# A two-layer attention and mixture-of-experts kernel: the work ahead of the first attention step divided anew among the engines

## The diff under test

Only the stage ahead of the first attention step is touched, apart from merged semaphores.

- ScalarE squares units 1, 3, 5, 6 and 7 of batch 0; GpSimd squares 0, 2 and 4. The squares go to eight places of their own in the halves of qT and kT that batch 1 uses later.
- VectorE, not GpSimd, runs the three Newton rounds for batch 0, and does so ahead of the statistics of tiles 16 to 31.
- The variances of tiles 4 to 15 are finished before the sums of batch 0, with their Newton rounds on GpSimd.
- The second layernorm of token groups 1, 2, 3, 6 and 7 runs on ScalarE; groups 0, 4 and 5 stay on VectorE.
- Of the weights for k and v, GpSimd scales those for k and VectorE those for v. The transfers of the weights are split, the constants other than the identity matrix come behind them, ScalarE runs one small copy at its start, and VectorE empties the bank of the first tokens.
- The order of the ring has qk 5 to 7 ahead of units 4 to 7 of batch 1, and the tokens, logits and first scores stand elsewhere among them.

```diff
 
 RING_FIRST = [("unit", u, 0) for u in range(NU)] + [("qk", 0, 0)] + \
-             [use for i in range(1, 8) for use in (("qk", i, 0), ("unit", i - 1, 1))] + [("unit", 7, 1)]
+             [use for i in range(1, 5) for use in (("qk", i, 0), ("unit", i - 1, 1))] + \
+             [("qk", i, 0) for i in range(5, 8)] + [("unit", i, 1) for i in range(4, 8)]
 RING_START = len(RING_FIRST)
 RING_STEP = len(step_order(0))
 RING_AT = {}
...
+        FIRST_SQ = [qkT[:, 1].rearrange("p c n -> p (c n)")[:, 512 * i:512 * i + 512] for qkT in (qT, kT) for i in range(4)]
+        XN2_DVE, XN2_ACT = (0, 4, 5), (1, 2, 3, 6, 7)
+        SQ_POOL, SQ_ACT = (0, 2, 4), (1, 3, 5, 6, 7)
...
-            sp.dma_start(const[:, :], a["const"]).then_inc(S["const_in"], 16)
+            sp.dma_start(ident, a["const"][:, C_ID:C_ID + P]).then_inc(S["ident_in"], 16)
             sp.dma_start(wqkv[:, 0:H * DH], a["L0_attn_w_q"]).then_inc(S["wq_in"], 16)
-            sp.dma_start(wqkv[:, H * DH:3 * H * DH], a["L0_attn_w_kv"]).then_inc(S["wkv_in"], 16)
+            sp.dma_start(wqkv[:, H * DH:2 * H * DH], a["L0_attn_w_kv"][:, 0:H * DH]).then_inc(S["wk_in"], 16)
+            sp.dma_start(wqkv[:, 2 * H * DH:3 * H * DH], a["L0_attn_w_kv"][:, H * DH:2 * H * DH]).then_inc(S["wv_in"], 16)
+            sp.dma_start(const[:, C_ID + P:C_END], a["const"][:, C_ID + P:C_END]).then_inc(S["const_in"], 16)
             sp.dma_start(nkp, a["nkp"]).then_inc(S["nkp_in"], 16)
...
-            def normalise(a_):
+            def normalise(a_, newton=True):
 
                 pool.wait_ge(S["seed_done"], a_ + 1)
                 y, n = rn[:, :, :].rearrange("p t n -> p (t n)"), 0
                 x = xh[:, :, :].rearrange("p t n -> p (t n)")
-                for _ in range(3):
+                if not newton:
+                    pool.wait_ge(S["newton"], (a_ + 1) * 12)
+                for _ in range(3 if newton else 0):
                     for out, i0, i1, op in ((nw1, y, y, ALU.mult), (nw2, nw1, x, ALU.mult),
                                             (nw1, nw2, c15, ALU.add), (y, y, nw1, ALU.mult)):
...
-            pool.wait_ge(S["wkv_in"], 16)
-            for k in range(2, 6):
+            pool.wait_ge(S["wk_in"], 16)
+            for k in range(2, 4):
                 w = wqkv[:, 512 * k:512 * k + 512]
-                pool.tensor_tensor(w, w, gamma0.to_broadcast([P, 512]), ALU.mult).then_inc(S["wkv_scaled"], 1)
-            squares(0, lambda i: ring_use(-1, ("unit", i, 0)))
-            normalise(0)
+                pool.tensor_tensor(w, w, gamma0.to_broadcast([P, 512]), ALU.mult).then_inc(S["wk_scaled"], 1)
+            for i in SQ_POOL:
+                t, k = UNITS[i]
+                pool.wait_ge(S["ring_evac"], ring_use(-1, ("unit", i, 0)) + 1)
+                r = raw[:, t, 512 * k:512 * k + 512]
+                pool.tensor_tensor(FIRST_SQ[i], r, r, ALU.mult).then_inc(S["sq_done"], 1)
+
+            pool.wait_ge(S["late_seeds"], 1)
+            y, x = RSTD2[:, :, 4:16], T4[:, :, 4:16]
+            w1, w2, w3 = (m[:, 0:24].rearrange("p (k i) -> p k i", k=2) for m in (nw1, nw2, c15))
+            for n in range(3):
+                pool.tensor_tensor(w1, y, y, ALU.mult).then_inc(S["late_roots"], 1)
+                pool.wait_ge(S["late_roots"], 4 * n + 1)
+                pool.tensor_tensor(w2, w1, x, ALU.mult).then_inc(S["late_roots"], 1)
+                pool.wait_ge(S["late_roots"], 4 * n + 2)
+                pool.tensor_tensor(w1, w2, w3, ALU.add).then_inc(S["late_roots"], 1)
+                pool.wait_ge(S["late_roots"], 4 * n + 3)
+                pool.tensor_tensor(y, y, w1, ALU.mult).then_inc(S["late_roots"], 1)
+                if n < 2:
+                    pool.wait_ge(S["late_roots"], 4 * n + 4)
+            normalise(0, newton=False)
             squares(1, lambda i: ring_use(-1, ("unit", i, 1)))
 
             def scale_out(b, p):
...
             def tokens(g):
-                pe.wait_ge(S["xn2_ready"], 4 * g + 4)
+                if g in XN2_DVE:
+                    pe.wait_ge(S["xn2_ready"], 4 * XN2_DVE.index(g) + 4)
+                else:
+                    pe.wait_ge(S["xn2_late"], 4 * XN2_ACT.index(g) + 4)
                 if g >= 2:
...
             pe.wait_ge(S["tok2_evac"], 1)
             for use in RING_FIRST:
                 if use[0] == "unit" and use[2] == 0 and use[1] < 4 or use[1:] in ((8, 0), (9, 0)):
                     k = UNITS[use[1]][1]
-                    pe.wait_ge(S["wq_scaled" if k < 2 else "wkv_scaled"], k % 2 + 1 if k < 2 else k - 1)
+                    pe.wait_ge(S[("wq_scaled", "wk_scaled", "wv_scaled")[k // 2]], k % 2 + 1)
                 if use == ("qk", 0, 0):
                     nulls()
                 ring_in(use, ring_bank(-1, use), -1, use[2])
                 if use[0] == "unit" and use[2] == 1:
 
                     u = use[1]
-                    if u == NQ - 1:
-                        pe.wait_ge(S["ring_evac"], ring_use(-1, ("qk", NQ - 1, 0)) + 1)
-                        scores(0, 0)
                     if u == 0:
                         logits(0)
-                    if u >= 2:
-                        tokens(u - 1)
-                    if u >= 3:
-                        logits(u - 2)
+                    if u == 1:
+                        tokens(1)
+                    if u == 2:
+                        logits(1)
+                        tokens(2)
+                    if u == 3:
+                        logits(2)
+                        tokens(3)
                     if u == 4:
+                        logits(3)
+                        tokens(4)
+                    if u == 5:
                         null_keys()
-                    if u == 5:
+                        tokens(5)
+                        logits(4)
+                    if u == 6:
                         null_weights()
-                    if u == 6:
-                        pe.wait_ge(S["wn_evac"], 1)
+                        tokens(6)
+                        logits(5)
+                    if u == 7:
+                        pe.wait_ge(S["null_evac"], 3)
                         null_scores(0)
             tokens(7)
             logits(6)
+            pe.wait_ge(S["ring_evac"], ring_use(-1, ("qk", NQ - 1, 0)) + 1)
+            scores(0, 0)
             logits(7)
             step(0, 0, 0, before=False)
...
 
+            act.wait_ge(S["ones_ready"], 1)
+            act.activation(small[:, 5:6], ones[:, 0:1], ACT.Copy)
             act.wait_ge(S["gamma_in"], 16)
             act.wait_ge(S["wq_in"], 16)
             for k in range(2):
@@ -1710,10 +1752,13 @@
 
             def tokens_out(g):
                 act.wait_ge(S["tok2_T"], g + 1)
-                dst = RA[:, 512 * g:512 * g + 512] if g else xa[:, :, :].rearrange("p i n -> p (i n)")
-                act.activation(dst, TBANK[g % 2][:, :], ACT.Copy).then_inc(S["tok2_evac"], 1)
-
-            tokens_out(0)
+                act.activation(RA[:, 512 * g:512 * g + 512], TBANK[g % 2][:, :], ACT.Copy).then_inc(S["tok2_evac"], 1)
+
+            def second_norm_late(g):
+                act.wait_ge(S["stats_ready"], 2 if g < 4 else 3)
+                for i in range(4 * g, 4 * g + 4):
+                    act.activation(XN2[i], RS_[:, i], ACT.Identity, bias=NMR2[:, 1, i:i + 1], scale=RSTD2[:, 1, i:i + 1])\
+                       .then_inc(S["xn2_late"], 1)
 
...
             for use in RING_FIRST:
-                if use == ("unit", 4, 0):
-                    first_norm(act, 0, 4, 1)
                 if use == ("qk", 0, 0):
-                    act.wait_ge(S["wqT_full"], 1)
+                    act.wait_ge(S["null_full"], 2)
                     for o in range(2):
                         ins = act.activation(wqT[:, 4 * o:4 * o + 4], SBANK[o][:, :].rearrange("p (c n) -> p c n", c=4),
                                              ACT.Copy)
                     ins.then_inc(S["wqT_evac"], 1)
                     act.wait_ge(S["scale_ready"], 1)
                 ring_out(use, ring_use(-1, use), ring_bank(-1, use), use[2])
-                if use[0] == "unit" and use[2] == 1 and use[1] >= 2:
-                    tokens_out(use[1] - 1)
+                if use == ("unit", NU - 1, 0):
+                    first_norm(act, 0, 4, 1)
+                if use[0] == "unit" and use[2] == 0 and use[1] in SQ_ACT:
+                    t, k = UNITS[use[1]]
+                    act.wait_ge(S["ring_evac"], ring_use(-1, use) + 1)
+                    act.activation(FIRST_SQ[use[1]], raw[:, t, 512 * k:512 * k + 512], ACT.Square).then_inc(S["sq_act"], 1)
+                if use == ("qk", 0, 0):
+                    second_norm_late(1)
+                if use in (("unit", 0, 1), ("unit", 1, 1)):
+                    second_norm_late(use[1] + 2)
+                if use in (("unit", 4, 1), ("unit", 5, 1)):
+                    second_norm_late(use[1] + 2)
+                if use[0] == "unit" and use[2] == 1 and 1 <= use[1] <= 6:
+                    tokens_out(use[1])
...
```

(145 more changed lines are left out.)

10 lines of the change are left out of this document (5 added, 5 removed).

## What the kernel has to compute

```python
def layer0(x):                      # (16, 256, 128), float32
    xn = layernorm(x)
    # attention: a second layernorm, 16 heads of 64, two null keys, cosine scores, ALiBi
    y = layernorm(xn) * gamma
    q, (k, v) = y @ w_q, split(y @ w_kv)
    q = q / norm(q, per head) * q_scale
    k = k / norm(k, per head) * k_scale
    s = softmax(8 * q @ k.T + alibi, causal) @ v @ w_out
    # experts: top-1 of 8 by the logits of xn
    top1 = argmax(xn @ gate_W + gate_b)
    f = gelu(xn @ W1[top1] + b1[top1]) @ W2[top1] + b2[top1]
    return x + s * silu(f)
```

## The kernel as it stood

| what | before |
|---|---|
| median time of 3 runs (lowest to highest) | 1042.24 us (1041.38 to 1045.62) |
| the profiled execution: its time, its span | 1041.04 us, 1039.2 us |
| busy share of the span: TensorE, VectorE, ScalarE, GpSimd | 93%, 67%, 61%, 63% |
| 20 to 30 us: busy us of TensorE, VectorE, ScalarE, GpSimd | 8.68, 9.31, 5.23, 6.61 |
| 30 to 40 us: the same | 4.52, 9.48, 1.87, 9.14 |
| 40 to 50 us: the same | 9.68, 9.70, 6.42, 5.66 |
| granted TensorE clock in these three stretches | 1.00, 0.66, 1.00 |

### Its profile

One profiled execution on the slowest core, in us unless ns is written; L12 is line 12 of the kernel. 1 busy time (PEld: TensorE's weight loads), 2 busy tenths in 40 slices (PEclk: granted clock), 3 DMA queues, 4 the chain that ended last, 5 costly groups with the idle time before them and its releaser, 6 DMA issues.

```text
span 1039.2 us, 21426 instructions
## 1 busy us (share of the span) xinstructions
PE 963.4 (93%) x6330; PEld 694.0 (67%) x6330; DVE 693.6 (67%) x2589; ACT 631.3 (61%) x1945; POOL 650.6 (63%) x803
## 2 busy tenths in 40 slices
PE   5799999999989979999999999999998999999965
PEld 2565565666658976666665665565666888999965
DVE  5988977876763335867768768677885474345634
ACT  4468776676755557677676775766765564443442
POOL 4664778888874544667766678778746651555540
PEclk9899999999989999999999999999999999999997
DMA  9300220212257782033032030331231134788759
GB/s 294 82 7 6 42 65 28 63 44 53 62 147 192 218 231 69 17 65 81 6 66 60 12 71 26 74 70 38 55 81 52 33 96 139 227 232 236 216 176 243
DMA packets 95443, 103.19 MB, mean 99 GB/s; under 512 B 10095, under 2 KB 83030, under 8 KB 95088
## 3 DMA queue, kind: packets, MB, share of 16 engines
q1 hardware_dynamic: 88752, 89.36, 33.6%
q0 software_dynamic: 6592, 12.65, 3.5%
HBM read 77.54 MB, written 23.50 MB: 97 GB/s over the span
## 4 chain that ended last, share of the span: by engine, by line
PE 48%; DVE 19%; POOL 9%; issue 8%; ACT 7%; DMA 5%; SPq 3%; POOLq 0%; DVEq 0%; ACTq 0%
PE bank L1346 8%; PE bank L823 7%; PE bank L834 7%; PE bank L1375 6%; DVE arena L2031 5%; PE bank L1402 5%; ACT arena L1758 4%; PE bank L1390 4%; PE bank L1365 3%; PE bank L1425 3%; DVE arena L2040 3%; POOL arena L1130 2%; POOL expert_rows L655 2%; POOL arena L1169 2%; DVE arena L1931 2%
## 5 line engine op out<-in xcount | busy, mean ns | idle before, releaser
L1758 ACT ACTIVATE arena<-arena 128x128 f32<-128x128 f32 (+1 forms) x512 | 226.9, 446 | 92.7 <-DVE arena L2031 92.4
L2031 DVE CUSTOM_DVE_ANT_0 arena<-bank,arena 128x128 f32<-128x128 f32 (+1 forms) x512 | 183.0, 413 | 105.9 <-PE bank L1375 102.6
L1346 PE MATMUL bank<-arena 128*128 128x512 f32 x384 | 209.9, 633 | 5.8 <-ACT arena L1747 3.0
L1130 POOL TENSOR_TENSOR arena<-arena 128x512 f32<-128x512 f32 x128 | 133.1, 1043 | 115.7 <-ACT arena L1734 99.9
L2040 DVE COPY arena<-bank 128x384 f32<-128x384 f32 x256 | 130.0, 549 | 19.1 <-PE bank L1390 18.7
L1145 POOL TENSOR_TENSOR arena<-arena 128x512 f32<-128x512 f32 x128 | 129.9, 1051 | 1.3
L1734 ACT ACTIVATE arena<-bank 128x512 f32<-128x512 f32 x192 | 112.7, 587 | 26.7 <-PE bank L1346 26.3
L1390 PEld LDWEIGHTS bank<-const,arena 128*128 128x128 f32 x768 | 91.2, 142 | 55.6 <-issue 55.1
L784 POOL DMA_INDIRECT expert_out<-arena x71 | 71.2, 1003 | 88.0 <-DVE arena L923 41.3
L1375 PE MATMUL bank<-arena 64*128 64x128 f32 (+1 forms) x1024 | 118.5, 350 | 2.2 <-DVE arena L2031 1.6
L1402 PE MATMUL bank<-arena 128*64 128x256 f32 (+1 forms) x1024 | 111.5, 339 | 5.4 <-DVE arena L2040 5.1
(11 more groups left out here) (304 smaller groups left out, 1645.7 us busy)
## 6 DMA issues: line engine op xcount, KB each, us to landing
arena<-in_wp SPq DMA_DIRECT2D x40, 514.0 KB, 3.6
arena<-recip_rows SPq DMA_DIRECT2D x30, 512.0 KB, 6.3
XN<-in_wp SPq DMA_DIRECT2D x24, 514.0 KB, 3.5
arena<-expert_rows SPq DMA_DIRECT2D x46, 129.0 KB, 3.0
arena<-in_b SPq DMA_DIRECT2D x64, 64.0 KB, 3.7
arena<-expert_out SPq DMA_DIRECT2D x16, 256.0 KB, 5.0
expert_out<-fill SPq DMA_DIRECT2D x11, 338.6 KB, 7.9
expert_rows<-fill SPq DMA_DIRECT2D x1, 2644.5 KB, 21.2
```

Of the source, the lines that this page charges most:

```text
L1130: pool.tensor_tensor(sq[:, i % 2], r, r, ALU.mult).then_inc(S["sq_done"], 1)
L1346: mm = pe.matmul(RING[bnk][:, :], xa[:, p, t * P:(t + 1) * P], wqkv[:, 512 * k:512 * k + 512], start=True, stop=True)
L1758: ins = act.activation(w, w, ACT.Exp, bias=nm[:, p, 16 * t + h:16 * t + h + 1], scale=-1.0, accum_out=den[:, p, 16 * t + h:16 * t + h + 1])
L2031: ins = v.tensor_tensor_reduce(out=SPb[:, c % 2, 384 * k + P * t:384 * k + P * t + n], in0=SBANK[k][:, P * t:P * t + n], in1=alibi[:, h, N ...
```

## Measured

New time over old: 0.9957, so close to no change.

| what | before | after |
|---|---|---|
| median of 13 runs each | 1042.97 us | 1039.12 us |
| ratio after to before, 95% interval | | 0.9957 [0.9939, 0.9975] |
| time and span of the profiled execution | 1041.04, 1039.2 us | 1042.83, 1041.0 us |
| mean granted TensorE clock of that execution | 0.984 | 0.981 |

The change makes the kernel faster by 0.43%: 4.5 us of 1043, with the interval from 2.6 to 6.4 us. The profiled execution after happens to be the longest of its kernel's twelve, 1.8 us longer than the profiled one of before, which is a short one of its kernel. So the two traces can't be subtracted to get the gain; they show by which steps it comes and goes.

What follows compares the result with a forecast made beforehand. TensorE, idle 6.66 us for GpSimd's first product and then almost without a gap, was taken to bound the rest of the stage. 7.3 + 1.5 - 1.5 = 7.3 us, so 1042.2 - 7.3 = 1035.0 us, range 1031.5 to 1039.5.

Steps and rivals of the forecast that it cites:

- The outcome held likeliest: Whole kernel: faster by over 0.5%, chance 0.75; within 0.5% had 0.23 and slower 0.02.
- The start of the products on GpSimd: Ahead of batch 0's first row maxima: GpSimd starts multiplying q and k near 27 us instead of 34.29, 7.3 us earlier.
- The slow start of TensorE behind its idle time: First transposes after TensorE's 6.66 us wait: the idle time goes nearly whole and the slow start with it, about 1.5 us more.
- ScalarE's norms in groups of four tiles between the evacuations of the ring: Second norm, 20 tiles moved from VectorE: pieces of 1.64 us between evacuations of the two-bank ring cost 1.5 us.
- The rival of the prediction: Statistics of tiles 16 to 31 come late, ScalarE's groups wait, some 3 us left, 1039 us; within 0.5% had chance 0.23.

## Afterwards

### Why the prediction was nearly right, and what it left out

The prediction was a gain of 7.3 us, to 1035.0 us, by an earlier start of GpSimd's q and k products. Measured are 4.5 us (ratio 0.9957, interval 0.9939 to 0.9975; medians 1042.97 and 1039.12 us). Direction and mechanism were right and the time lies in the range, 0.4 us from its upper end; the size was too large by some 3 us. The outcome held likeliest, faster by over 0.5% (0.75), isn't the one measured: 0.43%, with an interval on both sides of 0.5%.

**The main cause of the gain.** TensorE waited for GpSimd's products of batch 0, and they start at 28.23 us instead of 34.29, since the squares and the Newton rounds ahead of them were given to ScalarE and VectorE. With the changed kernel held back at this one place, so that the products started at 32.69 us, the time was 1047.25 us, a ratio of 1.0031 [1.0004, 1.0057] to the kernel before: the gain was gone. The changed kernel with only a wait near its start, which let the products begin at 26.97 us, ran beside this one and took 1042.67 us, so 5.7 us of later start cost 4.6 us. With the squares and rounds put back on GpSimd, and all else of the change kept, the products started at 32.99 us and the ratio was 1.0032 [1.001, 1.0055]. The rest of the change (norms on ScalarE, ring order, split transfers), taken together, showed no gain by itself.

**Step by step.**

- *The start of the products on GpSimd, predicted 7.3 us earlier: 6.1 us.* The missing 1.2 us come from the first microseconds. The weights of k now land sooner, and GpSimd scales them from 8.33 us on, just while VectorE normalises the first four tiles; those took 2.58 us instead of 1.12, and TensorE's first unit moved from 11.46 to 12.49 us. With GpSimd made to wait for these tiles they took 1.12 us again, the first unit came at 11.04 and the products at 26.97 us, just the predicted 27. TensorE's transposes then began at 28.15 us, 7.3 us earlier than before. In the changed kernel they began at 29.54 us, right behind TensorE's own earlier work: there it no longer waited for GpSimd, and 5.9 us is what reached TensorE. The collision was not the same in every execution: in the traces of five kernels that start alike, GpSimd began at 8.43, 8.76, 8.79, 9.12 and 9.16 us, and the tiles took 2.58, 1.84, 1.85, 1.11 and 1.11 us.
- *The slow start of TensorE behind its idle time, predicted 1.5 us back: up to 2.2 us.* Before, TensorE worked at half clock from 35.48 to 40.0 us, behind its idle time; afterwards this was gone, and the clock was 1.00 until 51.8 us. Of 4.5 us of work at half clock about half is won.
- *ScalarE's norms in groups of four tiles between the evacuations of the ring, predicted 1.5 us lost: 2.4 us.* From 29.54 to 51.84 us TensorE was idle for 2.69 us; before, from 35.48 to 61.58 us, for 0.32 us. The 1.5 us had been set without a working. No run took the groups away, so this is read from the trace alone. Most lies ahead of 42 us, where the chain of waits (start us, us, what) runs through the three groups:

```profile
30.82 0.57 ACT arena L1792
31.40 1.52 ACT arena L1760 x4
32.92 0.58 ACT arena L1792
33.49 0.49 ACT arena L1779
33.98 1.53 ACT arena L1760 x4
35.51 0.48 ACT arena L1794
35.99 0.49 ACT arena L1779
36.48 1.53 ACT arena L1760 x4
38.01 0.49 ACT RA L1755
```

  Here ScalarE (L1760 is the norm) is the bound and not TensorE: two banks give less slack than 1.5 us behind each of these three groups. The last two groups, at 46.14 and 48.63 us, cost nothing: TensorE has no idle time there.
- *The step that was missing: the clock after the start.* The sum took it for granted that TensorE, once busy, stays at full clock. In the profiled execution it ran at half clock (1.2 GHz of 2.4) from 51.8 to 68.9 us. Up to the first row maxima of the attention scores that is 9.57 us at half, 4.8 us of work, and it brings their start back to 61.41 us, where it had been at 61.58.

The terms close for this pair of traces: 5.9 us earlier start of TensorE, plus 2.2, minus 2.4 more idle time (2.69 against 0.32), minus 4.8, gives 0.9 us, against 0.2 us seen at the row maxima; work that moved across this mark with the new order, the first scores among it, may account for the rest, which wasn't followed up. The stretches in the windows view (us of TensorE's work behind the length, the granted clock third from the end), the changed kernel first, then the kernel before:

```profile
29.54:42.00 12.46, 10.16 (x62) 6.97 (x61) 11.91 (x50) 11.41 (x25) 8.74 (x9) 1.00 0.46 99
42.00:51.84 9.84, 9.45 (x66) 7.24 (x66) 7.24 (x30) 7.93 (x18) 4.56 (x5) 1.00 0.00 0
51.84:61.41 9.57, 9.57 (x43) 7.86 (x42) 3.39 (x12) 1.79 (x3) 2.23 (x5) 0.50 0.05 16
```

```profile
35.48:40.00 4.52, 4.52 (x15) 2.96 (x15) 4.42 (x5) 1.87 (x3) 4.52 (x5) 0.50 0.10 27
40.00:61.58 21.58, 21.26 (x148) 16.23 (x148) 20.29 (x51) 11.49 (x21) 10.70 (x11) 1.00 0.01 2
```

**How much the clock takes on the average.** Less than in that pair; it even gives. The changed kernel's twelve executions had mean clocks from 0.980 to 0.990: the three longest (1042.49 to 1042.83 us) had 0.986, 0.980 and 0.981, the two below 1035.1 us had 0.988 and 0.990. A straight line through the twelve gives 0.6 us for 0.001 of mean clock, which is about 2 us at half clock; through 31 executions of the kernel before it gives 0.9 us. The kernel before had 0.9837 and 0.9839 in two later sets of its runs, the changed kernel 0.9859: on the average the change still wins some clock, though it trades the low stretch behind the idle time for one later on. By the two straight lines 0.0022 more is worth 1.3 to 2.0 us, an estimate, and about what the prediction had put in for the slow start (1.5 us). With it the average closes without the 4.8 us: 5.9 us of earlier start, minus 2.4 for the ring, plus 1.3 to 2.0, gives 4.8 to 5.5 us, against 4.5 measured. So on the average the prediction's excess lies, by this estimate, in the start and in the ring; the long low stretch explains why the profiled execution shows nothing of the gain.

**What goes with the low stretch.** Of TensorE's work from 45 to 62 us a large part is products of 8, 4 and 32 columns (routing logits, null weights, null scores). Seven products of 256 columns put among them, 3 us more work, kept the clock at 1.00 up to 60.8 us in the profile, and ten executions had a mean clock of 0.986 to 0.992. Fourteen products of 8 columns at the same places, 2.8 us by estimate (eight of the instructions, which are four products, took 0.95 us, issued every 0.79 us), left the long low stretch in place (53.5 to 70.5 us), and nine executions had 0.981 to 0.985. The two kernels differ in the width and number of these products and in the matrix that they go through (the identity for the wide ones, weights for the narrow ones), which wasn't tested by itself; both were busy 8.00 of 8.00 us from 52 to 60 us by the records, and one had a granted clock of 1.00 there, the other of 0.59. The Trainium skill, in "TensorE: Matmul & The Clock Gate", section "What's actually happening", has the clock of TensorE (the PE) set by "how busy the PE has been recently". The low stretches behind idle times of 6.66 us (the kernel before) and 5.84 us (the products held back) agree with that; the one from 52 us on came without a pause in the records, and there the measurement decides.

The wide products did not pay: with them the kernel took 1044.34 us, ratio 1.0006 [0.9981, 1.0031] to the kernel before, and 1.7 us more than the changed kernel with only the wait ahead of GpSimd's weight scaling, which ran beside it.

**The rival of the prediction.** It said that VectorE's small operations, slowed down during the products, would make the norms of tiles 16 to 31 late and leave only 3 us. The slowing was there: five operations on 16 or 32 elements took 0.96 to 1.09 us each while GpSimd multiplied, against 0.19 us right behind it.

```profile
36.35 0.96 DVE L358 TENSOR_SCALAR arena<-arena 128x32 f32<-128x32 f32 x1
37.35 0.97 DVE L360 TENSOR_TENSOR arena<-arena 128x32 f32<-128x32 f32 x1
38.36 0.19 DVE L361 TENSOR_TENSOR arena<-arena 128x32 f32<-128x32 f32 x1
```

But the statistics were ready at 40.4 us, and ScalarE asked for them only at 46.1 us. No wait of TensorE goes back to it. The section "SBUF: two separate sides" of "SBUF — State Buffer" in the Trainium skill describes the pair of ports that VectorE and GpSimd share as an exclusive lock, held for a whole instruction. The slow operations began 1.00 us apart, the pace of GpSimd's multiplications (8.05 us for eight), so the trace agrees. That the median, 1039.12 us, lies where this rival put it (1039) is chance: its wait wasn't there.

### What to carry to other kernels

Where the engine that bounds a stage waits for a chain on another engine, shorten that chain and count the gain by the start of the first waiting instruction; then ask at what speed the bounding engine goes on: in the profiled execution 4.8 us of a lead of 6 us were lost again in 10 us at half clock. Work moved to an "idle" engine that also empties a ring of two banks isn't free: of five groups of 1.5 us in one piece three stopped the ring. And when one execution differs from another of the same kernel by more than the change is worth, compare marks inside the trace and the mean clock of each execution before explaining a difference of whole times.

### What the runs showed of the hardware

- TensorE's granted clock fell to half while its records show it without a pause, in a stretch with many products of 4 to 32 columns, and stayed low for 17 us (51.8 to 68.9, and 53.5 to 70.5 with more narrow products; 13.6 us in three further kernels). With seven 256-column products among them it was low for 3.4 us only, and the mean clock was 0.9888 over ten executions, against 0.9833 over nine with the narrow ones.
- Run-to-run spread of 7 to 12 us in a kernel of 1040 us goes in part with the mean granted clock: correlation -0.72 over twelve executions of the changed kernel, -0.71 over 31 and -0.51 over 19 of the kernel before.
- A transfer that lands 0.8 us sooner can cost time: with GpSimd at work on the weights of k from 8.33 us VectorE's first four tiles took 2.58 us, from 8.76 us 1.84, from 9.12 us 1.11. Moving a load forward moves the work behind it into someone else's way.
